# A prefill of DRAM moved to SyncE, and expert blocks pipelined one step deeper, in a scan, attention and expert kernel

## The diff under test

- SyncE issues the prefill, behind its loop over the attention's weights and ahead of the loads for the shared expert; ScalarE issued it at the start of the attention. `acc[0]` is no longer filled but for its last 128 rows: SyncE stores hid into it, once the shared expert is added.
- The registers with the blocks' experts are loaded without runtime bounds checks.
- Experts 8 to 11 are loaded ahead of block 0 and 12 to 15 between the first blocks. They are split in the first four steps (two, three, two and one), the rest by VectorE; before, one in each step, and four of the eight rests by GpSimd between its adds.
- In each step the turn back of the block before and the way down of the block before that follow the gate and up product; before, it was one less.
- The way down of the shared expert puts two tiles in a PSUM bank, and VectorE adds both at once.
- At the end `acc[2]`, `acc[0]` and `acc[1]` are read in this order; GpSimd adds two of them by pairs of tiles, VectorE the third.

```diff
 # attention, sync
+        sp.wait_ge(keep["blank_made"], 2)
+        zeros = space.blank[:, 0:D].rearrange("p (a f) -> p a f", a=1)
+        sp.dma_start(keep["xs"].rearrange("(b p) f -> p b f", p=P),
+                     space.blank.rearrange("p (a f) -> p a f", a=1).to_broadcast([P, BLOCKS, ROW])
+                     ).then_inc(keep["filled"], 16)
+        for acc in keep["acc"][1:]:
+            sp.dma_start(acc.rearrange("(b p) f -> p b f", p=P),
+                         zeros.to_broadcast([P, ACC_ROWS // P, D])).then_inc(keep["filled"], 16)
+        sp.dma_start(keep["acc"][0][T:ACC_ROWS, :], space.blank[:, 0:D]).then_inc(keep["filled"], 16)
 # attention, scalar
-        act.wait_ge(keep["blank_made"], 2)
-        act.dma_start(keep["xs"].rearrange("(b p) f -> p b f", p=P),
...
-        for zeros in keep["acc"]:
-            act.dma_start(zeros.rearrange("(b p) f -> p b f", p=P),
...
 # experts
+    LATE = ((8, 9), (10, 11, 12), (13, 14), (15,))
-    BY_POOL = (0, 9, 11, 13, 15)
+    def turned_after(b):
+        return {0: (1,), 1: (2,), 2: (3, 4)}.get(b, (b + 2,) if b + 2 < BLOCKS else ())
 # sync
+        sp.wait_ge(eh_done, EARLY)
+        sp.wait_ge(dn_ready, TT)
+        for e in (8, 9, 10, 11):
+            load_expert(e)
+        sp.wait_ge(dn_free, TT)
+        sp.dma_start(acc[0][0:T, :].rearrange("(i p) f -> p i f", p=P), hid[:]).then_inc(stored, 16)
         sp.wait_ge(routed, 2)
         load_block(0)
...
+        for k in (2, 0, 1):
             sp.wait_ge(added[k], last_added(k))
+            for i in range(0, TT, 2):
+                load_sums(k, space.accb[:, k - 1] if k else hid, i, ld_e[i // 2 + (TT // 2 if k == 1 else 0)])
 # gpsimd
+        pool.wait_ge(stored, LD0 + 16)
         for b in range(BLOCKS):
             add_block(b)
-            e = EARLY + 1 + 2 * b
-            if e < NE:
-                low_expert(e)
+        for i in range(0, TT, 2):
+            pool.wait_ge(ld_e[i // 2], LD0 + 16 * (NE // TT + 2))
+            nc.gpsimd.tensor_tensor(hid[:, i:i + 2, :], hid[:, i:i + 2, :], space.accb[:, 1, i:i + 2, :], ALU.add
+                                    ).then_inc(acc_summed, 1)
 # tensor
             _, values = nc.values_load_multi_w_load_instructions(
...
+                skip_runtime_bounds_check_because="VectorE makes it of counts and bounds it by the last expert")
         turn_block(0)
-        turn_block(1)
         for b in range(BLOCKS):
             gate_up_block(b)
-            if b:
-                down_block(b - 1)
-            if b + 2 < BLOCKS:
-                turn_block(b + 2)
-            turn_act(b)
+            if b >= 1:
+                turn_act(b - 1)
+            if b >= 2:
+                down_block(b - 2)
+            for later in turned_after(b):
+                turn_block(later)
 # scalar (vector alike)
         for b in range(BLOCKS):
             silu_block(b)
...
+            if b >= 1:
+                high_act(b - 1)
+            if b >= 2:
+                take_block(b - 2)
+            if b < len(LATE):
+                for e in LATE[b]:
+                    high_expert(e)
+            for later in turned_after(b):
+                high_block(later)
 # vector
+        for e in range(1, EARLY):
+            low_expert(e)
...
+            nc.vector.tensor_tensor(hid[:, i, :], hid[:, i, :], space.accb[:, 0, i, :], ALU.add
+                                    ).then_inc(sum_done, 1)
```

More of the change, by code:

```diff
@@ L150, in __init__ @@
         with ExitStack() as ctx:
-            self.accb = ctx.enter_context(nc.sbuf_tensor("e_accb", [P, ACCS, TT, D], F32))
+            self.accb = ctx.enter_context(nc.sbuf_tensor("e_accb", [P, ACCS - 1, TT, D], F32))
         with ExitStack() as ctx:
@@ L1428, in scalar @@
     def scalar(act):
-        act.wait_ge(keep["blank_made"], 2)
-        act.dma_start(keep["xs"].rearrange("(b p) f -> p b f", p=P),
-                      space.blank.rearrange("p (a f) -> p a f", a=1).to_broadcast([P, BLOCKS, ROW])
-                      ).then_inc(keep["filled"], 16)
-        for zeros in keep["acc"]:
-            act.dma_start(zeros.rearrange("(b p) f -> p b f", p=P),
-                          space.blank[:, 0:D].rearrange("p (a f) -> p a f", a=1).to_broadcast([P, ACC_ROWS // P, D])
-                          ).then_inc(keep["filled"], 16)
         def high_o(n, j, b):
@@ L1742, in expert_block @@
     y_ready, y_done, Y0 = dn_ready, dn_free, TT
+    sum_done, SUM0 = mean_sq, 2
     LN_PARTS = ((0, 4), (4, 6), (6, 8))
     EARLY = 8
-    BY_POOL = (0, 9, 11, 13, 15)
+    LATE = ((8, 9), (10, 11, 12), (13, 14), (15,))
     FIRST_TILES = ((0, 0), (1, 0), (0, 1), (1, 1), (2, 0), (2, 1))
@@ L1763, in rest_of_expert, with down_tile @@
                                            ALU.subtract).then_inc(done, 1)
-    def pool_below(e):
-        return sum(x in BY_POOL for x in range(e))
+    def down_tile(i):
+        return ps[:, 6 + i // 2 % 2, i % 2 * D:(i % 2 + 1) * D]
+    def turned_after(b):
+        return {0: (1,), 1: (2,), 2: (3, 4)}.get(b, (b + 2,) if b + 2 < BLOCKS else ())
     RANKS = ps[:, 5, 0:TT * NE].rearrange("p (t e) -> p t e", e=NE)
@@ L1798, in sync @@
         sp.wait_ge(d_done, SH_TILES)
+        sp.wait_ge(eh_done, EARLY)
[4 more added lines that the diff above has]
+        sp.dma_start(acc[0][0:T, :].rearrange("(i p) f -> p i f", p=P), hid[:]).then_inc(stored, 16)
         sp.wait_ge(routed, 2)
         load_block(0)
[L1801 to L1805, removed]
+        load_expert(12)
+        load_expert(13)
         load_block(1)
-        load_expert(11)
-        load_expert(12)
+        load_expert(14)
         load_block(2)
-        load_expert(13)
-        load_expert(14)
         load_block(3)
@@ L1815, in sync, with load_sums @@
             load_block(b)
-        for k in range(ACCS):
+        def load_sums(k, to, i, done):
+            sp.dma_start(to[:, i:i + 2, :],
+                         acc[k][i * P:(i + 2) * P, :].rearrange("(i p) f -> p i f", p=P)).then_inc(done, 16)
+        for k in (2, 0, 1):
             sp.wait_ge(added[k], last_added(k))
[L1818 to L1821, removed]
+            for i in range(0, TT, 2):
+                load_sums(k, space.accb[:, k - 1] if k else hid, i, ld_e[i // 2 + (TT // 2 if k == 1 else 0)])
         for i in range(TT):
@@ L1827, in sync @@
             sp.dma_start(out[:, i, :], hid[:, i, :]).then_inc(stored, 16)
-        sp.wait_ge(stored, LD0 + 16 * TT)
+        sp.wait_ge(stored, LD0 + 16 + 16 * TT)
     def gpsimd(pool):
@@ L1932, in down @@
         def down(i):
-            if i >= 2:
-                pe.wait_ge(dn_free, i - 1)
+            if i >= 4:
+                pe.wait_ge(dn_free, i - 3)
             for k in range(SH_TILES):
@@ L1938, in down @@
                     pe.wait_ge(al_done, 2 * k + (i > 0) + 1 if k == 2 else k + 1 + 2 * (i > 0))
-                mm = three_passes(nc, ps[:, 6 + i % 2, 0:D], [x[:, k, i * P:(i + 1) * P] for x in a],
-                                  [x[:, k, 2 * D:3 * D] for x in w], k == 0, k == SH_TILES - 1)
+                mm = three_passes(nc, down_tile(i), [x[:, k, i * P:(i + 1) * P] for x in a],
+                                  [x[:, k, 2 * D:3 * D] for x in w], k == 0 and i % 2 == 0, k == SH_TILES - 1)
             mm.then_inc(dn_ready, 1)
@@ L1966, in tensor @@
             _, values = nc.values_load_multi_w_load_instructions(
-                space.eb_int[0:1, at0:min(at0 + 24, BLOCKS)], engines=[mybir.EngineType.PE], min_val=0, max_val=NE - 1)
+                space.eb_int[0:1, at0:min(at0 + 24, BLOCKS)], engines=[mybir.EngineType.PE], min_val=0, max_val=NE - 1,
+                skip_runtime_bounds_check_because="VectorE makes it of counts and bounds it by the last expert")
             experts += values
@@ L1983, in gate_up_block @@
             if b == 0:
[L1984 to L1993, removed]
+                pe.wait_ge(el_pool, 1)
+            elif b < NE:
+                pe.wait_ge(el_dve, b)
             pe.wait_ge(xl_done, X0 + b + 1)
@@ L2025, in tensor @@
         turn_block(0)
-        turn_block(1)
         for b in range(BLOCKS):
             gate_up_block(b)
-            if b:
-                down_block(b - 1)
-            if b + 2 < BLOCKS:
-                turn_block(b + 2)
-            turn_act(b)
+            if b >= 1:
[4 more added lines that the diff above has]
+                turn_block(later)
+        turn_act(BLOCKS - 1)
+        down_block(BLOCKS - 2)
         down_block(BLOCKS - 1)
@@ L2154, in scalar @@
         high_block(0)
-        high_block(1)
         for b in range(BLOCKS):
             silu_block(b)
[L2158 to L2164, removed]
+            if b >= 1:
[7 more added lines that the diff above has]
+                high_block(later)
+        high_act(BLOCKS - 1)
+        take_block(BLOCKS - 2)
         take_block(BLOCKS - 1)
@@ L2295, in add_down @@
         def add_down(i):
-            dve.wait_ge(dn_ready, i + 1)
```

(28 more changed lines are left out.)

## The computation

```python
x2 = rmsnorm(hid, ln2_w).reshape(-1, h)
probs = softmax(x2 @ gate_w.T)
top_w, top_i = top_k(probs, 4)                       # then normed
g, u = (x2 of each token through w1 of each expert)  # I = 176
down = (silu(g) * u) through w2
routed = sum over the four experts of top_w * down
shared = silu(sg) * su @ sh_down_w.T
return hid + (routed + shared)                       # then layernorm
```

## Baseline

| | |
|---|---|
| median of three runs | 833.65 us (832.5 to 834.7) |
| profiled execution | 833.75 us, span 831.8 us |
| busy: PE, DVE, ACT, POOL | 678.6, 560.6, 467.8, 416.6 us |
| chain that ended last | PE 33%, issue 22%, POOL 20%, DVE 13%, ACT 5% |
| prefill of xs and acc, ACTq | 6791.5 KB once, 1152.0 KB three times |

### Its profile

The page is one execution under the profiler, slowest core; times in us unless marked ns, Lnnn a source line. Parts: engine busy times, 40 slices in busy tenths (PEclk is TensorE's granted clock), DMA queues, the critical chain, the costliest instruction groups (busy, mean ns, idle before and its releaser), DMA issues.

```text
span 831.8 us, 12525 instructions
## 1 busy us (share of the span) xinstructions
PE 678.6 (82%) x3733; PEld 522.2 (63%) x3733; DVE 560.6 (67%) x1346; ACT 467.8 (56%) x1088; POOL 416.6 (50%) x350
## 2 busy tenths in 40 slices
PE   7978999999896079999999999998971566888830
PEld 3434445465455068999899989888761555777720
DVE  3699999989993058766784876787692364444417
ACT  4699778777661047655773674665750363444521
POOL 1009989996898004332341432233557647556530
PEclk9998999999999579999999999999986698999965
DMA  8033444332412950100010111000617725666653
GB/s 317 8 63 101 124 89 116 102 114 90 89 51 77 317 188 26 53 26 26 27 33 20 35 41 32 20 22 19 240 57 266 214 42 88 101 105 108 95 117 117
DMA packets 47640, 78.54 MB, mean 94 GB/s; under 512 B 4800, under 2 KB 31040, under 8 KB 47456
## 3 DMA queue, kind: packets, MB, share of 16 engines
q1 hardware_dynamic: 29600, 56.18, 22.8%
q0 software_dynamic: 8304, 10.90, 7.9%
q10 hardware_dynamic: 9680, 10.76, 4.2%
HBM read 55.25 MB, written 22.57 MB: 94 GB/s over the span
## 4 chain that ended last, share of the span: by engine, by line
PE 33%; issue 22%; POOL 20%; DVE 13%; ACT 5%; DMA 3%; ACTq 3%; POOLq 0%; SPq 0%; DVEq 0%
PE ps L599 7%; POOL acc L1866 4%; POOL xs L1857 4%; POOL a_p L1210 4%; PE ps L1084 4%; PE ps L1086 3%; PE ps L1085 3%; POOL m_ring L456 3%; ACTq L1435 3%; PE ps L548 2%; DVE m_ring L953 2%; POOL a_wl L1204 2%; PE ps L2020 2%; PE ps L504 2%; PE ps L557 2%
## 5 line engine op out<-in xcount | busy, mean ns | idle before, releaser
L1210 POOL TENSOR_TENSOR a_p<-a_p,a_rs 128x128 f32<-128x128 f32 x124 | 58.9, 507 | 200.4 <-DVE a_rs L1567 200.4
L599 PE MATMUL ps<-m_ring,ident 128*128 128x512 f32 x256 | 121.0, 600 | 5.4 <-POOL m_ring L456 5.3
L448 POOL TENSOR_TENSOR m_ring<-m_du,m_b_sb 128x1024 f32<-128x1024 f32 x31 | 73.3, 2365 | 59.7 <-DVE m_ring L940 59.7
L456 POOL TENSOR_TENSOR m_ring<-m_ring,m_c_sb 128x1024 f32<-128x1024 f32 x40 | 94.3, 2362 | 15.3 <-DVE m_ring L953 13.8
L1866 POOL DMA_INDIRECT acc<-e_y,raw x47 | 73.6, 1565 | 45.8 <-ACT e_y L2151 42.8
L599 PEld LDWEIGHTS ps<-m_ring,ident 128*128 128x128 f32 x256 | 46.9, 191 | 49.9 <-issue 37.2
L1456 ACT ACTIVATE a_p<-a_p,a_nmax 128x128 f32<-128x128 f32 (+1 forms) x128 | 57.0, 447 | 37.5 <-DVE a_nmax L1560 37.3
L953 DVE TENSOR_TENSOR_SCAN m_ring<-m_first,ps 128x1024 f32<-128x1024 f32 x32 | 72.8, 2276 | 6.6 <-ACT ps L802 4.5
L953 DVE TENSOR_TENSOR_SCAN m_ring<-ps,m_ring 128x1024 f32<-128x1024 f32 x32 | 72.7, 2273 | 0.1
L2020 PE MATMUL ps<-e_moe,e_at 88*128 x282 | 48.4, 310 | 23.6 <-DVE e_at L2363 23.6
L2351 DVE TENSOR_TENSOR e_xt<-ps,e_xt 128x256 fp32r<-128x256 f32 x47 | 19.9, 424 | 69.5 <-ACT e_xt L2132 69.5
(11 more groups left out here) (276 smaller groups left out, 2080.3 us busy)
## 6 DMA issues: line engine op xcount, KB each, us to landing
raw<-in_attn_w SPq DMA_DIRECT2D x20, 512.0 KB, 3.4
m_c_sb<-bc SPq DMA_DIRECT2D x40, 256.0 KB, 3.5
e_raw<-in_moe_w SPq DMA_DIRECT2D x16, 608.0 KB, 6.9
m_b_sb<-bc SPq DMA_DIRECT2D x32, 256.0 KB, 4.1
xs<-raw ACTq DMA_DIRECT2D x1, 6791.5 KB, 24.6
raw<-xs SPq DMA_DIRECT2D x47, 144.5 KB, 2.6
acc<-raw ACTq DMA_DIRECT2D x3, 1152.0 KB, 14.2
e_accb<-acc SPq DMA_DIRECT2D x12, 256.0 KB, 5.5
```

What stands on the lines that cost most here:

```text
L448: nc.gpsimd.tensor_tensor(split(slot(n)), du[:, pair_of(ph):pair_of(ph) + 2, halves(ph)], b_sb[:, k % B_BUFS:k % B_BUFS + 1, :].to_broadca ...
L456: nc.gpsimd.tensor_tensor(split(slot(n)), split(slot(n)), c_sb[:, k % C_BUFS:k % C_BUFS + 1, :].to_broadcast([P, 2, HALF]), ALU.mult).then ...
L599: nc.tensor.matmul(ps[:, Y_BANK + c, :], ident[:, :], slot(n)[:, c * HALF:(c + 1) * HALF], start=False, stop=False, skip_group_check=True) ...
L1210: nc.gpsimd.tensor_tensor(p[:, b, cols], p[:, b, cols], rs[:, b, t:t + 1].to_broadcast([P, count]), ALU.mult).then_inc(norm_done, 1)
```

## A guess before measuring

The prediction took ScalarE's prefill issue, the ring of engines in the expert blocks and VectorE's tail adds as the bounds. Gains of 24.5 + 23 + 6 = 53.5 us gave 780 us, between 764 and 798.

## On the chip

Faster: a run takes 8.5% less time than it did.

The kernel takes 763.03 us (762.6 to 763.43, four runs) in place of 834.17 us in the same session: a ratio of 0.9148, with a 95% interval from 0.913 to 0.9166.

The account below looks back on a forecast made before the run.

Parts of the forecast that it names:

- All three places it named: Between scan and attention, the expert blocks, and the tail after the last landing: gains of 24.5, 23 and 6 us.
- the two large terms of its sum: Prefill moved off ScalarE ahead of the attention, 24.5 us; expert blocks made one step deeper, 23 us.
- The prefill was priced by its issuing: Between scan and attention: ScalarE only issues the prefill from 269.86 to 294.57 us; nearly all of 24.7 us gained.
- The period of a block: Expert blocks: one step more of depth takes some 0.3 us off 2.70; 2.4 expected, 2.45 used for 44 adds.
- The mechanism: Expert blocks are bound by the ring from TensorE to ScalarE to VectorE and back, not by the scatter.
- The third add: Start of the blocks: block 3 can't be read before the last scatter lands (657.14 us), so this add comes near 667.
- The splits taken from GpSimd: First blocks: GpSimd loses four splits that stood between its first adds; no size of its own given.
- The register loads: Loads of the blocks' experts into registers end earlier, though mostly under the scatters; no size given.
- The tail: End of kernel: 16 of 24 VectorE adds of 0.44 us go, 7 us, taken as 6.
- The way to a slower kernel: Prefill delays the shared expert's weights by 25 us, late splits delay first blocks, scatters limit pace; 838 us, chance slower 0.02.
- That late splits would hold up the first blocks: Part of the slower case: later splits on ScalarE and VectorE delay the first blocks; no separate size.
- the 838 us: Time given for the slower case, where scatters into one buffer can't follow faster than 2.7 us.

## Afterwards

### Why the prediction was right in its direction and too small

The kernel became faster by 71.1 us, from 834.17 to 763.03. The forecast said 780 us, 53.5 us of gain, between 764 and 798. All three places it named did gain, and so the direction was right; the two large terms of its sum were too small. The main cause is the prefill off ScalarE: the kernel before, with that alone changed, took 799.15 us, 34.2 us less. The second is the depth of the block pipeline: the kernel after without it took 781.93 us, 18.9 us more.

1. **The prefill was priced by its issuing, 24.7 us (24.5 in the sum); it was worth 34.2.** This is the step that failed, with 9.7 of the 17.6 us that the sum lacked. The issue was read from the chain of waits, which begins that piece at 269.86 us. But ScalarE had been held since 258.9: its instructions run in order, and ahead of the prefill stood its wait for rows that GpSimd blanks behind its own part of the scan. The attention's first products lay ready behind that wait. The kernel after, with nothing added but that wait on ScalarE, took 773.59 us, 10.6 us more at the median of four runs between 771.0 and 777.0. The size could have been read from the trace of before: the first copy of the attention shows 35.71 us of idle time ahead of it.

2. **The period of a block was forecast at 2.4 to 2.45 us; it became 2.13, and 2.16 on average.** The mechanism was right: with the old order put back in the kernel after, the adds came 2.69 us apart again, and 33 of them took 88.8 us in place of 71.2. The size was off. Before, TensorE is shown busy for 78.55 of 88.71 us, 2.38 us for each of 33 blocks, and its idle time is 0.31 us a block. Taking that idle time out of 2.69 gives the 2.4 of the forecast as if it were a floor. After, 39 blocks take 82.96 us of busy time, 2.13 each, with no fewer matmuls (16 a block in both). So a quarter of a microsecond of what is shown busy went with the gaps: with another matmul close behind, each takes less of the time line. The profile's page says that ends of matmuls are modelled; the Trainium skill, "Perfetto Trace Analysis", section "Tensor Engine Instruction (MATMUL, LD_WEIGHTS)", says likewise that the end is estimated and not observed, and this trace fits that: 2.38 against 2.13 us for the same matmuls. The forecast's own period also rested on luck. It divided the 126.9 us from the third to the last add by 47 blocks; there are 44 periods in them, 2.88 us each, and 2.70 only happens to lie near the 2.69 of the later blocks. The early ones, 3.9 us apart from the third to the tenth add, came down to 2.4, and these 10.8 us stood in no term; some 6 us of that gain are still there with the old order put back. In all, the stretch from the third to the last add took 96.5 us, 30.4 less, where the forecast had 44 times 2.45 in it, 19.1 less.

3. **The third add was forecast some 6 us earlier, counted from the first scatter; it came 1.4 us earlier (61.0 after 62.4).** The forecast looked at block 3, which waits for the last scatter. It left out what the deeper order costs at the start: the first add stands behind one more product of gate and up, and TensorE waited 11.6 us for VectorE's splits of experts in the first steps. With the old order put back, and the same loads and splits, there was no such wait and the third add came 57.4 us after the first scatter, 5.1 earlier than before. So some 3.6 us of what the depth gained were paid here. The change also puts four experts and the store of hid ahead of block 0's rows on SyncE, which land 13.65 us after their issue; that this costs time against before isn't shown, as TensorE began with them 27.6 us after the first scatter, and 32.5 before.

4. **The splits taken from GpSimd were counted as on the path, without a size. They are, for 6 us.** With four of them back between its first adds, the kernel took 769.03 us. They delay GpSimd's adds and also hold VectorE, whose pick of a block's weights took 3.68 us beside one of them in place of 0.22, so that TensorE stood 2.1 us. How the 6 us divide between the two wasn't tried. From there on TensorE has next to no slack: of 6.4 us lost at the fifth add, 5.9 are still lost at the last.

5. **The register loads were held to be mostly covered, and by the end they are.** With the bounds checks put back the kernel took 764.22 us, which can't be told from 763.03. The loads took 18.3 us, but in this order block 0's rows are late anyway, and TensorE went on some 2 us behind them. The third add came 3.7 us later and the last one 1.4.

6. **The tail was forecast at 6 us and gave 7.1**, read from the two traces alone: from the last landing to the end 28.2 us before and 21.0 after.

7. **The way to a slower kernel did not come.** It had the prefill hold up the loads for the shared expert by its whole length. In its new place it is issued from 471.43 to 498.15 us, the first of those loads follows at 499.20, and with the prefill alone moved the first scatter is as early (576.63 us) as with the whole change (576.77). Nor did GpSimd's adds hold the blocks to 2.7 us: they came every 2.13. That late splits would hold up the first blocks did come true (point 3). No sum stands behind the 838 us that the forecast gave to this way.

Put together, the prefill alone gives 34.2, the depth 18.9 and the moved splits 6.0 us, each from a run; the tail 7.1 from the traces. That is 66.2 of 71.1. The rest, of which the bounds checks may be 1.2, isn't assigned to a single part: the parts were taken out or put in one at a time, and they act on each other at the first blocks.

### What to carry to other kernels

An engine that issues a transfer is lost for all that stands behind it in order, for its wait as well as for its issuing; so price such a move by the idle time ahead of the engine's next real instruction (35.7 us here, for a gain of 34.2) and not by the rows of the issue (24.7). When a ring of engines is deepened, the busy time that is shown per block is not the floor, as busy time of matmuls can shrink when they close up (2.38 to 2.13 us). A deeper ring also fills more slowly, so price its first steps by themselves. And when the pace has moved to an engine with next to no gaps, what the first blocks lose can stay lost: 5.9 of 6.4 us with the splits on GpSimd, though only 1.4 of 3.7 with the bounds checks.

### What was not expected of the hardware

**The issue of a small transfer took far longer than that of a large one ahead of it.** On ScalarE, before, the issue of 6791.5 KB took 0.39 us, and those of three times 1152.0 KB behind it 24.72 us together; on SyncE, after, it was 0.39 and then 22.75 us for two. The big transfer landed 24.6 and 26.1 us after its issue, so the later issues went on while it drained. They did not wait for all of it: on ScalarE the first of the three was over at 285.65 us, some 8 us before it landed. What they wait on wasn't tried. The Trainium skill, "Perfetto Trace Analysis", section "What 'DMA-bound' means", has the slices on the issuing engine's track as the making of descriptors and not the moving of data. This trace agrees in that 0.39 us says nothing of the 24.6 us of moving.

**VectorE is held where it and GpSimd both read from SBUF.** In the run with GpSimd's splits put back, a split of VectorE that takes 1.42 us (median) took 4.21 beside one of GpSimd (timeline). VectorE's pick of a block's weights, 0.22 us at the median, took 2.21, 3.68 and 3.67 beside the other three. GpSimd's four splits took 3.32 to 3.37 us; in the kernel before they took 2.8 beside the same pick, and why they differ isn't shown.

```profile
626.04 3.36 POOL L1764 TENSOR_TENSOR e_moe<-e_raw,e_moe 128x1216 fp32r<-128x1216 f32 x1
626.49 4.21 DVE L1764 TENSOR_TENSOR e_moe<-e_raw,e_moe 128x1216 fp32r<-128x1216 f32 x1 [2.86 <-ACT e_moe L2068]
```

At the end of the kernel after it is the same (timeline): while GpSimd adds, an add of VectorE takes 1.02 us, and 0.39 once GpSimd is done.

```profile
742.51 5.09 POOL L1884 TENSOR_TENSOR hid<-hid,e_accb 128x512 f32<-128x512 f32 x4 [6.71 <-DMA hid<-acc]
...
746.86 1.02 DVE L2394 TENSOR_TENSOR hid<-hid,e_accb 128x256 f32<-128x256 f32 x1
...
748.35 0.39 DVE L2394 TENSOR_TENSOR hid<-hid,e_accb 128x256 f32<-128x256 f32 x1
```

The Trainium skill, "SBUF — State Buffer", section "Who interferes with whom", says that a VectorE instruction with two inputs in SBUF contends with a GpSimd instruction that reads SBUF, and that issue order decides which of the two is blocked. These rows agree on the contention: 4.21 against 1.42 us, and 1.02 against 0.39. On the order they are less clear: the pick of 3.68 us starts at 641.30 us, 0.31 ahead of GpSimd's split, and it is still the one that is held, to the end of that split. Between the adds of the tail the contention costs about 1.2 us (two adds, 0.6 each). In the blocks it held VectorE for some 12 us over the four splits; how much of the 6 us that these splits cost comes from it wasn't tried.
